# A fused window attention, Nyström attention and mixture-of-experts kernel: x loaded by SyncE, attention 2 read in place, a smaller value convolution, counts moved, expert chunks of 12, 20, 20 and 12 token tiles

**Profile.** One profiled execution on the slowest core, in us unless ns is written; L12 is line 12 of the kernel. 1 busy time (PEld: TensorE's weight loads), 2 busy tenths in 40 slices (PEclk: granted clock), 3 DMA queues, 4 the chain that ended last, 5 costly groups with the idle time before them and its releaser, 6 DMA issues. The chain is left out here.

```text
span 1481.8 us, 45417 instructions
## 1 busy us (share of the span) xinstructions
PE 1257.4 (85%) x17502; PEld 1039.1 (70%) x17502; DVE 922.6 (62%) x2366; ACT 819.3 (55%) x1984; POOL 748.9 (51%) x856
## 2 busy tenths in 40 slices
PE   5889898899769999788999999699954889999960
PEld 3566666666558888548898989688853788988950
DVE  2666666677637676226877878699843646555552
ACT  1465655556448888424464545356644766666630
POOL 2343344434387776005564747222217767774575
PEclk9999999999879999799998989799956999999985
DMA  3100000000020000029000000111042334555552
GB/s 44 28 25 23 24 22 26 27 23 20 5 67 27 24 27 24 8 73 257 3 4 3 4 3 4 32 36 37 20 117 79 105 118 131 160 153 142 137 137 62
DMA packets 144593, 83.69 MB, mean 56 GB/s; under 512 B 39248, under 2 KB 139024, under 8 KB 144400
## 3 DMA queue, kind: packets, MB, share of 16 engines
q1 hardware_dynamic: 127760, 59.96, 14.9%
q0 software_dynamic: 8192, 16.79, 3.6%
q10 hardware_dynamic: 8448, 4.20, 1.0%
HBM read 35.82 MB, written 40.89 MB: 52 GB/s over the span
## 5 line engine op out<-in xcount | busy, mean ns | idle before, releaser
L1159 POOL TENSOR_TENSOR pi_base<-pi_wy,pi_lin 128x320 f32<-128x320 f32 x192 | 159.2, 868 | 158.4 <-ACT pi_lin L1124 158.4
L525 POOL TENSOR_TENSOR wa_sc<-wa_sc,wa_mx 128x1024 f32<-128x1024 f32 x64 | 121.7, 1902 | 203.8 <-DVE wa_mx L340 203.8
L1850 POOL DMA_INDIRECT x_sorted<-moe_vn,moe_idx x128 | 131.0, 1024 | 78.3 <-DVE moe_idx L1775 39.9
L1797 DVE SCALAR_TENSOR_TENSOR moe_act<-moe_g,moe_ws,moe_sil 128x256 f32<-128x256 f32 x184 | 80.5, 479 | 125.8 <-ACT moe_sil L1636 123.9
L1858 POOL DMA_INDIRECT moe_gb<-y_sorted,moe_idx x128 | 121.8, 951 | 67.0 <-issue 33.5
L1123 ACT ACTIVATE pi_w<-pi_ps 128x256 f32<-128x256 f32 x192 | 87.2, 454 | 87.9 <-PE pi_ps L1064 87.9
L1139 DVE SCALAR_TENSOR_TENSOR pi_cub<-pi_ps,pi_wy 128x320 f32<-128x320 f32 x192 | 94.4, 492 | 64.0 <-ACT pi_lin L1124 45.1
L1064 PE MATMUL pi_ps<-pi_wy 64*64 64x80 f32 x3072 | 112.5, 230 | 5.2 <-issue 5.2
L334 DVE TENSOR_TENSOR wa_sc<-wa_s,wa_bm 128x512 f32<-128x512 f32 x128 | 82.3, 685 | 53.8 <-PE wa_s L217 53.8
L1070 PE MATMUL pi_ps<-pi_cub,pi_w 64*64 64x80 f32 x3072 | 113.3, 231 | 2.6 <-issue 2.6
L1064 PEld LDWEIGHTS pi_ps<-pi_wy 64*64 64x64 f32 x3072 | 109.7, 134 | 5.7 <-issue 5.6
(11 more groups left out here) (230 smaller groups left out, 3103.4 us busy)
## 6 DMA issues: line engine op xcount, KB each, us to landing
moe_xr<-x_sorted SPq DMA_DIRECT2D x92, 128.0 KB, 2.6
y_sorted<-moe_yo SPq DMA_DIRECT2D x92, 128.0 KB
wa_x_in<-in_x ACTq DMA_DIRECT2D x16, 256.0 KB, 2.7
wa_kx<-wa_kT SPq DMA_DIRECT2D x256, 16.0 KB
q_scratch<-lm_qs SPq DMA_DIRECT2D x32, 128.0 KB, 1.7
at_qT<-q_scratch SPq DMA_DIRECT2D x32, 128.0 KB, 2.1
out<-keep_t SPq DMA_DIRECT2D x32, 128.0 KB
x_sorted<-pi_zeros SPq DMA_DIRECT2D x2, 1984.0 KB
```

The source lines that it names most:

```text
L525: pool.tensor_tensor(sc[u][:, :, :], sc[u][:, :, :], mx[u][:, :].unsqueeze(2).to_broadcast([P, HEADS, E]), ALU.subtract).then_inc(s["sub_d ...
L1159: pool.tensor_tensor(base[i][:, :, :], wy[i][:, :, :], lin[i][:, :, :], ALU.subtract).then_inc(s[f"base_done{i}"], 1)
L1850: pool.indirect_dma_start(out=x_sorted[c][:, :], out_offset=bass.IndirectOffsetOnAxis(ap=idx[:, k, FIRST[c] + T:FIRST[c] + T + 1], axis=0) ...
```

**Starting point.**

| what | us |
|---|---|
| median of 3 runs (lowest, highest) | 1483.55 (1480.25, 1483.78) |
| the profiled execution, its own time | 1483.54 |
| its span | 1481.8 |
| PE busy, 30 to 376 us (window attention), granted clock 0.96 | 305.7 of 346 |
| PE busy, 625 to 655 us (value convolution, 64 matmuls 128x512, clock 1.00) | 28.5 |
| PE busy, 655 to 950 us (pseudo-inverse) | 267.4 of 295 |
| first scatter of chunk 0; last scatter of chunk 1 ends | 1106.2; 1183.7 |
| last TensorE work of the experts ends | 1431.7 |
| GpSimd gathers without a gap at 1.25 us each; last one ends | 1471.6 |

**Task.**

```python
x = x + window_attention(group_norm(x))          # 8x8 windows, 16 heads of 8
t = tokens(x)                                    # 32 sequences of 256 tokens
# Nystrom attention, 8 heads of 16, 64 landmarks
attn2_inv = pinv(softmax(q_l @ k_l.T))           # 6 rounds: z = 0.25 z(13I - xz(15I - xz(7I - xz)))
out = attn1 @ attn2_inv @ (attn3 @ v)
out = out + conv(v, w_res, taps=33, pad=16)      # along the tokens, one filter for each head
t = t + x_ln + out @ w_out + b_out
# top 2 of 8 experts for each token
h = einsum(ln(t), W1) + b1;  a, g = split(h);  t = t + sum_e w_e * ((silu(a) * g) @ W2_e + b2_e)
```

**Patch.** Loads of x move from ScalarE's queue to SyncE's; the group variance matmul comes after the transposes; the convolution computes the neighbour half from the 32 rows that its taps reach, and all matmuls in output halves of 64 partitions; the copy of attention 2 (`am`) goes, and the copies of y are taken at the end of the group before; `counts(0)` and `exp(0)` come before the rest of chunk 1's routing; the chunks are 12, 20, 20 and 12 tiles (they were 8, 20, 24 and 12).

```diff
-CHUNKS = (8, 20, 24, 12)
+CHUNKS = (12, 20, 20, 12)
...
 # window attention, SyncE
+            load_x(sp, 0, 0)
+            load_x(sp, 1, 1)
...
             def step(sp, k, par, a2, a1):
+                if a1:
+                    load_x(sp, k + 2, par)
                 if a2:
                     spread_k(sp, k + 1, par ^ 1)
-            schedule(sp, step)
+            for k in range(STEPS):
+                step(sp, k, k % 2, k + 1 < STEPS, k + 2 < STEPS)
...
 # window attention, TensorE
-                if k + 2 < STEPS and u == 2:
-                    group_var(pe, k + 2, n - 3)
                 if n >= 3:
                     transpose_o(pe, n - 3)
                 if 0 <= n - 2 < N:
                     transpose_p(pe, n - 2)
+                if k + 2 < STEPS and u == 2:
+                    group_var(pe, k + 2, n - 3)
...
 # window attention, ScalarE
-            load_x(act, 0, 0)
-            load_x(act, 1, 1)
...
-                    if a1 and u == 0:
-                        load_x(act, k + 2, par)
                     if l3:
                         copy_o(act, l3[0], l3[2])
...
 # value convolution
                 for c_out in range(2):
-                    for c_in in range(2):
-                        m = pe.matmul(conv_ps[h % 2][c_out][:, :, :], toep[:, h, 1 - c_in + c_out, :], v[:, :, c_in, h, :],
-                                      start=(c_in == 0), stop=(c_in == 1))
+                    for half in range(2):
+                        out = slice(64 * half, 64 * half + 64)
+                        pe.matmul(conv_ps[h % 2][c_out][out, :, :], toep[:, h, 1, out], v[:, :, c_out, h, :], start=True, stop=(half == c_out))
+                for c_out in range(2):
+                    rows, out = (slice(96, 128), slice(0, 64)) if c_out else (slice(0, 32), slice(64, 128))
+                    m = pe.matmul(conv_ps[h % 2][c_out][out, :, :], toep[rows, h, 2 * c_out, out], v[rows, :, 1 - c_out, h, :], start=False, stop=True)
...
 # pseudo-inverse
-        am = sb("am", [P, LP, LM])
...
+        def own(g, i):
+            n = SLOTS * g + i
+            return a_all[:, n * LP * LM:(n + 1) * LP * LM].rearrange("p (j m) -> p j m", j=LP)
...
-                    pe.wait_ge(s[f"am_ready{i}"], g + 1)
+                    at_least(pe, s[f"z_out{i}"], 2 * g)
...
+                            pe.wait_ge(s[f"y_in{i}"], 2 * (g + 1))
...
+            def take_y(n, i):
+                for hh in range(2):
+                    dve.tensor_copy(wy[i][HALF[hh], :, LM:WID], own_block(y_all, n, hh)[HALF[hh]]).then_inc(s[f"y_in{i}"], 1)
+
+            for i in range(SLOTS):
+                take_y(i, i)
             for g in range(IMGS // SLOTS):
-                for i in range(SLOTS):
-                    n = SLOTS * g + i
-                    for hh in range(2):
-                        dve.tensor_copy(wy[i][HALF[hh], :, LM:WID], own_block(y_all, n, hh)[HALF[hh]]).then_inc(s["y_in"], 1)
-                    dve.tensor_scalar(am[i][:, :, :].rearrange("p j m -> p (j m)"), a_all[:, n * LP * LM:(n + 1) * LP * LM],
-                                      1.0, None, ALU.mult).then_inc(s[f"am_ready{i}"], 1)
...
                     for hh in range(2):
                         dve.tensor_scalar(own_block(y_all, n, hh)[HALF[hh]], prod(i, LD)[HALF[hh]], crinv[HALF[hh], 0:1], None,
-                                          ALU.mult).then_inc(s["z_done"], 1)
+                                          ALU.mult).then_inc(s[f"z_out{i}"], 1)
+                    if g + 1 < IMGS // SLOTS:
+                        take_y(n + SLOTS, i)
...
 # experts, TensorE
                 logits(1, g)
+                if g == 0:
+                    counts(0)
                 if g + 2 < groups(1):
                     transpose_rows(1, g + 2)
-            counts(0)
             counts(1)
...
 # experts, ScalarE
+                if g == 2:
+                    exp(0)
             copy_rows(1, groups(1) - 1)
-            exp(0)
             exp(1)
```

More of the change, by code:

```diff
@@ L120, in heads_out, with load_x @@
             return o_ps[:, 0:HEADS * (HD + 1)].rearrange("p (h d) -> p h d", h=HEADS)[:, :, c]
[L122 to L125, removed]
+        def load_x(sp, k, par):
+            at_least(sp, s["xT_ready"], k - 1)
+            at_least(sp, s["xb_ready"], k - 1)
+            sp.dma_start(x_in[par][:, :, :], a["x"][bass.ds(4 * k * P, 4 * P), :].rearrange("(a p) c -> p a c", p=P)
                          ).then_inc(s[f"x_loaded{par}"], 16)
@@ L1071, in cubic, with apply @@
                 return m
-            def apply(i):
+            def apply(g, i):
                 for j in range(LP):
                     for r in HALF:
-                        m = pe.matmul(prod(i, LD)[r, j, :], am[i][r, j, :], wy[i][r, j, LM:WID], start=True, stop=True)
+                        m = pe.matmul(prod(i, LD)[r, j, :], own(g, i)[r, j, :], wy[i][r, j, LM:WID], start=True, stop=True)
                 return m
@@ L1088, in _ @@
                 for i in range(SLOTS):
-                    pe.wait_ge(s[f"am_ready{i}"], g + 1)
+                    at_least(pe, s[f"z_out{i}"], 2 * g)
                     for b in range(2):
-                        m = pe.transpose(bank[i][:, P * b:P * b + P], am[i][:, 2 * b:2 * b + 2, :].rearrange("p j m -> p (j m)"), ident[:, :])
+                        m = pe.transpose(bank[i][:, P * b:P * b + P], own(g, i)[:, 2 * b:2 * b + 2, :].rearrange("p j m -> p (j m)"), ident[:, :])
                     m.then_inc(s[f"at_ready{i}"], 1)
@@ L1108, in _ @@
                     pe.wait_ge(s[f"wy_ready{i}"], 7 * g + 7)
-                    apply(i).then_inc(s[f"z_ready{i}"], 1)
+                    apply(g, i).then_inc(s[f"z_ready{i}"], 1)
         @block.scalar
```

**Forecast.** TensorE was taken to bound window attention, convolution and pseudo-inverse, GpSimd's indirect DMAs the experts' start and end. Gains of 17, 7, 9, 3 and 6 us were summed as 42, some lost to TensorE's clock: 1444 us, range 1424 to 1464.

**Effect.** Run time went down by 2.8%.

| what | us |
|---|---|
| median of 4 runs (lowest, highest) | 1442.89 (1439.44, 1443.37) |
| the kernel before beside it, median of 4 runs | 1483.66 |
| ratio to the kernel before, 95% interval | 0.9722 (0.9698 to 0.9746) |
| span of the profiled execution | 1437.6 |

A forecast was written before the change was run, and what follows sets the result against it.

The forecast's parts named there:

- Window attention, forecast 17 us: Window attention: ScalarE's copies end earlier and the group variance wait is covered; 1.5 us in 14 steps, 21 us, taken as 17.
- Convolution, forecast 7 us: Value convolution: two output halves overlap, so a head costs three full matmuls instead of four; 7 us less.
- Its way to a slower kernel: Whole kernel: no overlap (12.5 us more), longer first scatter unrecovered (10 us), window attention trades waits; 1497 us, slower 0.02.
- Pseudo-inverse, forecast 9 us: Pseudo-inverse: results and copies of y go slot by slot; 2.4 us at each of three turns, 1.5 us at the start.
- Experts, forecast 9 us gained: Experts: longer chunk 0 shrinks the 15.2 us wait for chunk 1, 3 us gained; fewer gathers at the end, 6 us.
- The forecast's net delay of the first tile: Experts' start: eight more scatters of 1.26 us delay the first tile by 10 us, less about 2 us by earlier counts.
- The forecast's last term: Experts' end: GpSimd has eight gathers less before the last chunk's, which started 6.7 us late; 6 us gained.

**Why the prediction came out right in total, with two of its steps wrong.**

The kernel went from 1483.66 to 1442.89 us, 41 us less, against a forecast of 1444 and a range of 1424 to 1464. The main cause, worth about half of it, is window attention: ScalarE no longer waits at the load of x for GpSimd's sum of x and the bias. With only the load put back on ScalarE the kernel took 1463.5 us, 20 us more, and ScalarE waited 29.3 us there; with the load on ScalarE but behind its copies of the attention output and of the transposed scores the kernel took 1438.5 us, so that the wait was the price and not the issue. The total came out by luck: window attention gave 12 us more than forecast in the traces, and the experts stage 13 us less.

**Window attention, forecast 17 us, found 29.2.** The mechanism was right, the term was mis-sized. The forecast took 1.5 us of removed waits in each of 14 steps (0.8 for ScalarE's late copies, 0.7 ahead of the group variance), 21 us, and then cut it because part would come back as other waits. TensorE's idle time did fall by 19.2 us. What was missing was the clock: the same instructions were busy for 10.0 us less, at a granted clock of 0.99 instead of 0.96. With the load alone put back, 10.4 of 25.9 us were busy time. The trace before had shown slow stretches: eight transposes took 1.91 us at a clock of 0.50 where they otherwise took 1.04. The forecast had taken the clock for a loss, while fewer waits gave it back. The waits for ScalarE's copies go with most of it: with only the group variance put back, seven waits of 0.7 us ahead of it left the clock at 1.00 for 143 us, where the kernel before, with 12.7 us of waits for these copies beside six of them, had 0.95. The group variance matmul behind the transposes is the smaller part: put back alone, ahead of them, it cost 7.4 us in the profile and 6 us in the times, whose intervals overlap.

**Convolution, forecast 7 us, found 4.9.** Matmuls into two output halves do overlap, as the projection of v had shown in the kernel before, and so do the two 32-row pieces: four of their instructions took 1.0 us where four full ones took 1.8. A head took 2.97 us instead of 3.56. The forecast took three full matmuls, 2.67 us, and left out some 0.15 us at each change between the two shapes, twice in a head (the eight instructions took 1.93 us where this rate gives 1.78, the four 1.04 where it gives 0.89). Its way to a slower kernel had no overlap at all for 12.5 us more; by the rate before, six full matmuls instead of four would have been 14.2 us more. That case did not arise. The Trainium skill, TensorEngine Tiling (Array Packing), Theoretical Speedup, gives up to 2x for a dimension of at most 64; the trace agrees for the first eight instructions of a head, 1.9 us where eight full ones took 3.6.

**Pseudo-inverse, forecast 9 us, about right.** The forecast had results and copies of y alternate, so that the transposes start sooner between groups, and left out the copy of attention 2. The two traces say 14.7, but with this stage alone as before the kernel lost 7 us in the times and 9.5 in the profile. Each turn of groups fell from 14.4 to 12.2 us (forecast 2.4 less). The remaining 5 us of the first comparison did not come back with the old code; the stage scatters by some 5 us between profiles.

**Experts, forecast 9 us gained, found 4.4 lost.** This is the step that failed. The forecast said that TensorE waited 15.2 us for chunk 1's rows, and that four more tiles in chunk 0 would cover most of it. That wait stands at the first tile of chunk 0, as a count of the tiles from it shows; it grew to 20.2 us. All 92 tiles follow the first one, so its delay of 7.2 us (57.9 us after the stage's start instead of 50.7) passed through; between the first tile and the last matmul 3.9 us came on top, and 6.7 us were saved behind it. The forecast's net delay of the first tile, 8 us, was close only since two of its terms were off the other way: the earlier counts brought 8.1 us and not 2, and the chunk sizes cost 15.3 us and not 10, of which 5.6 are the routing of twelve tiles instead of eight, left out of the sum. With the old chunk sizes alone put back the kernel took 1432.1 us, 11 us less: the chunk sizes as made cost more than the earlier counts gained (8.7 us of the stage).

Nor did the forecast ask what chunk 0's 24 gathers, 16 before, do with 12 buffers that come free only as VectorE sums over them. GpSimd stood 21 us in them until these sums began, so that chunk 3's scatter and chunk 1's gathers came late and TensorE waited 5.7 and 2.8 us. With chunk 0's sums four steps earlier, at step 36 where the kernel before had them, the kernel took 1430.1 us, 12 us less than as changed. With the sums from step 36 in both, the new sizes (1430.1 us) and the old ones (1432.1 us) are alike within their intervals: the first tile comes 15.3 us later with the new sizes, and that is paid back by 8 us between it and the last matmul and by 7 us behind that.

The forecast's last term, a gain of 6 us behind the last expert matmul by fewer gathers, held: with the new sizes the end is 6.9 us nearer to that matmul.

Put together, with one part at a time put back the times give 20 us for the load, 6 for the group variance, 7 for the pseudo-inverse and 11 lost by the chunk sizes, and the traces 4.9 for the convolution and 8.7 for the earlier counts, which had no run of their own. That is 36 of the 41 us. Where the other 5 come from is not shown; they lie within the scatter of these figures.

**What to carry to other kernels.**

Before a wait is used in a sum, find the tile it belongs to: a total of "15.2 us, once" in a list of waits says nothing of where in the stage it stands. On the engine that bounds a stage, a removed wait may return more than itself, since matmuls behind waits can run at the lower clock; here 10 us of busy time went with 19 us of idle time. When the sizes of work on an in-order queue change, go through what stands behind them in that queue (scatters, gathers, sums by step number): a few more items than there are buffers can stop it far from where the size was changed.

**What the runs showed of the hardware.**

- Matmuls of 32 rows and 64 outputs in opposite corners of the array, into different banks, ran side by side: four instructions of 512 columns in 1.0 us, against 0.445 us for each full one. Each change between this shape and 128 rows with 64 outputs cost some 0.15 us.
- After a wait of 5.66 us TensorE's next matmuls took 1.91 to 2.04 us instead of 1.03 to 1.05, at a granted clock of 0.50 from 1286 to 1292 us (1.2 of 2.4 GHz); with seven waits of 0.7 us (4.8 us in all) in 143 us of window attention it stayed at 1.00, and with six of them and 12.7 us of waits for copies beside it was 0.95.
- With identical code the pseudo-inverse stage took 270.7 to 275.9 us over six profiles, and 280.2 and 285.4 in its old form, so a stage's difference between two single profiles is known to some 5 us only.
